# Rows of x transposed by block loads and VectorE in place of TensorE, and loops with hinted back branches

### Which function is being tuned?

```python
def similarity_layer(h, mask, W_lang, W_grav, W_V, W_O, gate, log_sigma):
    z_l, z_g, v = h @ W_lang.T, h @ W_grav.T, h @ W_V.T
    zn  = z_l / maximum(norm(z_l), EPS)
    A_l = maximum(zn @ zn.T, 0) * not_eye
    sq  = sum(z_g * z_g, -1, keepdims=True)
    d2  = maximum(sq + sq.T - 2 * z_g @ z_g.T, 0)
    A_g = exp(-d2 / (2 * sigma * sigma)) * not_eye
    K   = w_l * row_stochastic(A_l, mask) + (1 - w_l) * row_stochastic(A_g, mask)
    return (K @ v) @ W_O.T
x = layernorm(x + similarity_layer(x, adj, ...))    # twice, with weights of its own each time
```

### What does the change do?

x is loaded in 32x32 blocks: within each quarter of 32 partitions and each chunk of 128 features, a partition holds 32 features of one row per block, in runs of 128 bytes. VectorE turns each 32x32 block around in place, after which x_tr holds x with the features on the partitions. ScalarE and VectorE then split x_tr from SBUF into xT2, and the items t0 to t3 leave TensorE's order and the PSUM ring. The two first block transposes of a turn stand ahead of the first diagonal on VectorE, the two others behind it. The next load waits until the low parts are written. The loops of all engines are made with a hint on the branch back. The diff, cut to its core:

```diff
+def hinted_loop(nc, engine, start, end):
+
+    return nc.Fori(start, end, engines=bass.OrderedEngineSet([engine.engine]), hint_back_edge=True)
...
+BLOCK = 32
+
+
+def pair_blocks(out, pair, b, quarter):
+
+    return out.rearrange("(g s) (i b) (t q a) -> g q b t (s i) a", s=b, b=BLOCK, q=P // BLOCK, a=BLOCK)[pair, quarter]
...
-        self.x_tr = sb("x_tr", [P, self.BATCHES * C // P, D])
+        self.x_tr = sb("x_tr", [P, D // P, self.BATCHES * C])
...
+    def load_blocks(self, sp, pair):
+        for quarter in range(P // BLOCK):
+            rows = slice(BLOCK * quarter, BLOCK * (quarter + 1))
+            sp.dma_start(self.x_tr[rows].rearrange("p t (i a) -> p t i a", a=BLOCK),
+                         pair_blocks(self.out, pair, self.BATCHES, quarter)).then_inc(self.xtr_loaded, 16)
...
-            with engine.Fori(2, BATCH // 2 - 1) as half:
+            with hinted_loop(nc, engine, 2, BATCH // 2 - 1) as half:
...
-FULL = ("t0", "t1", "t2", "r0", "t3", "v0", "r1", "v1", "h0", "v2", "v3", "h1",
+FULL = ("r0", "v0", "r1", "v1", "h0", "v2", "v3", "h1",
...
-                with engine.Fori(layer * PAIRS // 2, (layer + 1) * PAIRS // 2 - 1) as two:
+                with hinted_loop(nc, engine, layer * PAIRS // 2, (layer + 1) * PAIRS // 2 - 1) as two:
...
-                    sp.wait_ge(ring_free, order.filled("t3"))
-                    sp.dma_start(x_tr[:], pair_rows(following)).then_inc(xtr_loaded, 16)
+                    sp.wait_ge(xT_ready, ND * u + 2 * ND)
+                    operands.load_blocks(sp, following)
...
+            def x_high(u, par, t):
+
+                act.wait_ge(xT_raw, ND * u + ND + t + 1)
+                nc.scalar.activation(xT2[1 - par][:, HI, t], x_tr[:, t], ACT.Copy).then_inc(xT_hi, 1)
...
+                x_highs(0)
                 halves_out(0, 0)
-                highs("t0")
+                x_highs(1)
                 halves_out(0, 1)
-                highs("t1", "t2")
+                x_highs(2)
                 halves_out(1, 0)
                 exps(0)
-                highs("t3")
+                x_highs(3)
                 halves_out(1, 1)
...
+            def x_transposed(u, par, t):
+
+                dve.wait_ge(xtr_loaded, BLOCK_LOADS * u + 2 * BLOCK_LOADS)
+                nc.vector.transpose(x_tr[:, t], x_tr[:, t]).then_inc(xT_raw, 1)
+
+            def x_low(u, par, t):
+
+                dve.wait_ge(xT_hi, ND * u + ND + t + 1)
+                nc.vector.tensor_tensor(xT2[1 - par][:, LO, t], x_tr[:, t], xT2[1 - par][:, HI, t].bitcast(F32),
+                                        ALU.subtract).then_inc(xT_ready, 1)
...
+                x_transposes(0, 1)
                 diagonals(0, 0)
-                lows("t0")
+                x_transposes(2, 3)
+                x_lows(0)
                 diagonals(0, 1)
                 squares(0)
-                lows("t1", "t2")
+                x_lows(1, 2)
                 diagonals(1, 0)
                 cosines(0)
-                lows("t3")
+                x_lows(3)
                 gaussians(0)
...
-            def transpose_x(order, name):
-                bank, t = claim(order, name), int(name[1])
-                for i in range(BC):
-                    ins = nc.tensor.transpose(ring[:, bank, i * P:(i + 1) * P], x_tr[:, i, t * P:(t + 1) * P], ident[:])
-                ins.then_inc(ring_full, 1)
...
+                            if name == "l0":
+                                pe.wait_ge(xT_ready, ND * u + 2 * ND)
                             projection(order, name, par)
...
                 half_gram(0, 0)
-                x_chunks(0)
                 half_gram(0, 1)
-                x_chunks(1, 2)
                 half_gram(1, 0)
                 column_norms(0)
                 add_transposed(0)
-                x_chunks(3)
                 half_gram(1, 1)
```

More of the change, by code:

```diff
@@ L89, in load @@
         if first:
-            sp.dma_start(self.x_tr[:], pair_chunks(self.out, 0, self.BATCHES)).then_inc(self.xtr_loaded, 16)
+            self.load_blocks(sp, 0)
             self.load_z(sp, 0)
@@ L264, in _ @@
                 load_x(n + 3)
-            with sp.Fori(3, BATCH - 3) as n:
+            with hinted_loop(nc, sp, 3, BATCH - 3) as n:
                 load_residual(n)
@@ L726 @@
 BANKS = 4
-OPENING = ("a0", "a1", "a2", "a3", "t0", "t1", "t2", "t3", "b0", "b1", "b2", "b3",
+OPENING = ("a0", "a1", "a2", "a3", "b0", "b1", "b2", "b3",
            "l0", "l2", "l1", "l3", "g0", "g2", "g1", "g3")
 ATTEND = ("r0", "v0", "r1", "v1", "h0", "v2", "v3", "h1")
-FULL = ("t0", "t1", "t2", "r0", "t3", "v0", "r1", "v1", "h0", "v2", "v3", "h1",
+FULL = ("r0", "v0", "r1", "v1", "h0", "v2", "v3", "h1",
         "k0", "l0", "k1", "l2", "k2", "l1", "k3", "l3", "g0", "g2", "g1", "g3")
-TURNOVER = ("t0", "t1", "t2", "r0", "t3", "v0", "r1", "v1", "h0", "v2", "v3", "h1",
+TURNOVER = ("r0", "v0", "r1", "v1", "h0", "v2", "v3", "h1",
             "a0", "a1", "a2", "a3", "b0", "b1", "b2", "b3",
@@ L840, in kernel_similarity_layers @@
         first_vo = sem("first_vo")
+        xT_raw = sem("xT_raw")
+        xT_hi = sem("xT_hi")
+        xT_ready = sem("xT_ready")
         gram_full = sem("gram_full")
@@ L866, in kernel_similarity_layers @@
         START = 1
+        BLOCK_LOADS = 16 * (P // BLOCK)
         LAST = PAIRS - 1
@@ L886, in target @@
             i = int(name[1])
-            if name[0] == "t":
-                return xT2[1 - par][:, HI, i], xT2[1 - par][:, LO, i]
             if name[0] in "lg":
@@ L900, in _ @@
         def _(sp):
-            sp.wait_ge(ring_free, FIRST.filled("t3"))
-            sp.dma_start(x_tr[:], pair_rows(1)).then_inc(xtr_loaded, 16)
+            sp.wait_ge(xT_ready, ND)
+            operands.load_blocks(sp, 1)
             sp.wait_ge(ring_free, FIRST.filled("b3"))
@@ L924, in _ @@
                 more = layer < LAYERS - 1
-                with sp.Fori(0, PAIRS - 2) as pair:
+                with hinted_loop(nc, sp, 0, PAIRS - 2) as pair:
                     step(layer * PAIRS + pair, pair, pair + 2, FULL, layer)
@@ L929, in _ @@
             sp.wait_ge(y_stored, START + 16 * B * LAYERS * PAIRS)
-            sp.wait_ge(xtr_loaded, 16 * LAYERS * PAIRS)
+            sp.wait_ge(xtr_loaded, BLOCK_LOADS * LAYERS * PAIRS)
         @block.gpsimd
@@ L936, in _ @@
             nc.gpsimd.memset(unread[:], 0.0).then_inc(y_stored, START)
-            with pool.Fori(0, LAYERS * PAIRS) as u:
+            with hinted_loop(nc, pool, 0, LAYERS * PAIRS) as u:
                 for b in range(B):
@@ L969, in layer_scalars @@
                 nc.scalar.activation(inv_s2[:], small[:, 1:2], ACT.Exp, scale=-2.0).then_inc(scalar_exp, 1)
+            def x_high(u, par, t):
+                act.wait_ge(xT_raw, ND * u + ND + t + 1)
+                nc.scalar.activation(xT2[1 - par][:, HI, t], x_tr[:, t], ACT.Copy).then_inc(xT_hi, 1)
             layer_scalars(0)
+            for t in range(ND):
+                x_high(-1, 1, t)
             act.wait_ge(wvo_full, 1)
@@ L1009, in normalise, with x_highs @@
                                              scale=rstd[:, i:i + 1]).then_inc(y_ready, 1)
+                def x_highs(*chunks):
+                    if "l0" in names:
+                        for t in chunks:
+                            x_high(u, par, t)
+                x_highs(0)
                 halves_out(0, 0)
-                highs("t0")
+                x_highs(1)
                 halves_out(0, 1)
-                highs("t1", "t2")
+                x_highs(2)
                 halves_out(1, 0)
                 exps(0)
-                highs("t3")
+                x_highs(3)
                 halves_out(1, 1)
@@ L1080, in layer_scalars @@
                 nc.vector.tensor_copy(small[:, 5:6], inv_s2[:]).then_inc(coef_ready, 1)
+            def x_transposed(u, par, t):
[5 more added lines that the diff above has]
+                                        ALU.subtract).then_inc(xT_ready, 1)
             dve.wait_ge(consts_loaded, 48)
             layer_scalars(0)
+            for t in range(ND):
+                x_transposed(-1, 1, t)
             for c in range(NC):
@@ L1091, in _ @@
                                     ALU.subtract).then_inc(first_vo, 1)
+            for t in range(ND):
+                x_low(-1, 1, t)
             for name in OPENING:
@@ L1196, in row_moments, with x_transposes, x_lows @@
                     nc.vector.tensor_scalar(nmean[:, of], mv[:, of, 0], -1.0, None, ALU.mult).then_inc(ve_ready, 1)
+                def x_transposes(*chunks):
+                    if "l0" in names:
+                        for t in chunks:
+                            x_transposed(u, par, t)
+                def x_lows(*chunks):
+                    if "l0" in names:
+                        for t in chunks:
+                            x_low(u, par, t)
+                x_transposes(0, 1)
                 diagonals(0, 0)
-                lows("t0")
+                x_transposes(2, 3)
+                x_lows(0)
                 diagonals(0, 1)
```

(9 more changed lines are left out.)

### What does the profiler show before the change?

How to read it: one execution, slowest core, us unless ns; L and a number is a source line. 1 busy time by engine, 2 the same in 40 slices (tenths; PEclk the granted TensorE clock), 3 DMA queues, 4 the chain that set the end, 5 groups by cost and what they waited for, 6 DMA issues and landing times.

```text
span 2024.0 us, 33916 instructions
## 1 busy us (share of the span) xinstructions
PE 1976.0 (98%) x10560; PEld 1671.2 (83%) x10560; DVE 1361.4 (67%) x4168; ACT 930.8 (46%) x1898; POOL 469.6 (23%) x493
## 2 busy tenths in 40 slices
PE   6999999999999999999999999999999999999998
PEld 5888888886888888888888888788888888888886
DVE  6888888886566666666666665566666656666665
ACT  4777777775333343333333433333334334333333
POOL 4877878783000000000000000000000000000000
PEclk9999999999999999999999999999999999999999
DMA  2223333352311212112111121211121221121111
GB/s 85 105 101 117 104 114 104 114 189 87 104 63 62 73 68 81 68 62 83 62 62 62 64 71 54 104 63 63 62 73 62 74 82 62 63 82 63 62 42 63
DMA packets 82900, 161.04 MB, mean 80 GB/s; under 512 B 4203, under 2 KB 4971, under 8 KB 82828
## 3 DMA queue, kind: packets, MB, share of 16 engines
q1 hardware_dynamic: 82828, 160.26, 22.7%
HBM read 109.91 MB, written 50.33 MB: 79 GB/s over the span
## 4 chain that ended last, share of the span: by engine, by line
issue 70%; POOL 5%; POOLq 0%; ACT 0%; ACTq 0%
POOL l_rstd L945 2%; POOL l_rn L941 2%; POOL l_nmr L947 0%; POOLq L937 0%; POOLq L944 0%; POOLq L946 0%; POOLq L940 0%; ACT l_s L1008 0%; ACTq L775 0%; POOL l_expo L934 0%; POOL l_unread L936 0%; POOLq L113 0%
## 5 line engine op out<-in xcount | busy, mean ns | idle before, releaser
L1308 PE MATMUL wide<-l_uT,l_xT 128*128 128x512 f32 x1536 | 380.1, 397 | 0.0
L1248 PE MATMUL l_ring<-l_wvo,l_xT 128*128 128x512 f32 x1536 | 371.2, 394 | 0.0
L1248 PEld LDWEIGHTS l_ring<-l_wvo,l_xT 128*128 128x128 f32 x1536 | 283.8, 188 | 56.4
L1308 PEld LDWEIGHTS wide<-l_uT,l_xT 128*128 128x128 f32 x1536 | 281.6, 188 | 55.7 <-issue 0.5
L1048 DVE TENSOR_TENSOR l_uT<-l_ring,l_uT 128x512 fp32r<-128x512 f32 x256 | 177.0, 691 | 206.7 <-ACT l_uT L954 206.0
L954 ACT ACTIVATE l_uT<-l_ring 128x512 fp32r<-128x512 f32 x256 | 152.5, 596 | 329.7 <-PE l_ring L1248 329.7
L1248 PE MATMUL l_ring<-l_xT,l_wl 128*128 128x512 f32 x960 | 238.9, 390 | 0.0
L1248 PE MATMUL l_ring<-l_xT,l_wg 128*128 128x512 f32 x960 | 222.8, 389 | 0.0
L945 POOL TENSOR_TENSOR l_rstd<-l_ve,l_expo 128x2 f32<-128x2 f32 x64 | 44.1, 690 | 757.3 <-DVE l_nmean L1196 757.3
L1248 PEld LDWEIGHTS l_ring<-l_xT,l_wl 128*128 128x128 f32 x960 | 180.3, 188 | 38.3
L1248 PEld LDWEIGHTS l_ring<-l_xT,l_wg 128*128 128x128 f32 x960 | 180.2, 188 | 37.4
(11 more groups left out here) (139 smaller groups left out, 3016.4 us busy)
## 6 DMA issues: line engine op xcount, KB each, us to landing
l_x_tr<-out_x SPq DMA_DIRECT2D x32, 1024.0 KB, 5.4
l_x_res<-out_x SPq DMA_DIRECT2D x32, 1024.0 KB, 5.4
out_x<-l_s SPq DMA_DIRECT2D x64, 512.0 KB, 2.8
a_x_in<-in_x SPq DMA_DIRECT2D x32, 512.0 KB, 3.3
a_x_res<-in_x SPq DMA_DIRECT2D x32, 512.0 KB, 3.3
out_x<-a_yout SPq DMA_DIRECT2D x32, 512.0 KB, 2.8
l_stage_a<-in_wl SPq DMA_DIRECT2D x2, 1024.0 KB, 7.8
l_stage_b<-in_wg SPq DMA_DIRECT2D x2, 1024.0 KB, 10.9
```

Source lines behind the costliest of these rows:

```text
L1248: ins = nc.tensor.matmul(ring[:, bank], lhs(l, k), rhs(r, k), start=(n == 0), stop=(n == 3 * len(ks) - 1))
L1308: ins = nc.tensor.matmul(gram[:, i], xT2[par][:, l, k, i * P:(i + 1) * P], uT2[:, r, k, :, b * C:(b + 1) * C], start=(n == 0), stop=(n == ...
```

### How fast was the old version?

| what | value |
|---|---|
| median of 3 runs | 2026.19 us |
| profiled execution: its own time, its span | 2025.83 us, 2024.0 us |
| TensorE matmuls, busy | 1976.0 us (98%), 10560 instructions |
| VectorE, busy | 1361.4 us (67%) |
| ScalarE, busy | 930.8 us (46%) |
| mean granted TensorE clock | 0.997 |
| 512 transposes of x_tr on TensorE | 71.3 us busy, mean 272 ns of one |
| load of x_tr, 1024 KB, median from issue to landing | 5.4 us |
| DMA packets in all | 82,900 |

### Did it help?

Change in run time: -2.6%.

The changed kernel takes 1972.92 us (median, 1971.18 to 1974.56) where the kernel before takes 2025.86 us beside it: a ratio of 0.9738, 95% interval 0.9721 to 0.9754, or 53 us less. The forecast was 1974 us.

What follows compares the result with a forecast made beforehand. TensorE was taken to bound the similarity layers: 1.71 us less a turn, 53 us in 31 turns, about one more in the opening, about 1 us taken off for stalls, giving 1974 us, range 1963 to 1992.

Steps and rivals of the forecast that it cites:

- The main cause: Two similarity layers: TensorE's matmuls follow without a gap, so taking sixteen transposes out of a turn saves its time.
- The size of a turn's loss: Similarity layers: each turn but the last loses 1.71 us on TensorE, 53 us in 31 turns.
- 0.22 us for the two Gram products: TensorE's turn: a Gram product behind transposes takes 2.84 us, not 2.73 us; this 0.11 us goes twice.
- The third group of four: TensorE's turn: the last four transposes, taken to cost 0.35 us like the first four.
- The doubt: Load of x: 1 MB in 128-byte runs, sixteen times the packets; estimate 10 to 25 us, some 32 us available.
- the bound: Load of x: 8,192 packets on 16 engines at 89 ns each bound it at about 45 us.
- The strongest way to slower: Load of x: short packets cost like long ones, turns grow about 11 us, kernel about 2370 us; slower overall 0.14.
- as was assumed: VectorE: four block transposes a turn, near 0.69 us each if they cost what a 128x512 pass costs.
- the 1 us that was taken off for stalls in the turns: Whole forecast: about 1 us deducted from the gain for stalls.
- the step that failed: Loops' branches back: neighbouring turns begin alike on TensorE, so no back-edge cost was seen and hints were given nothing.
- one microsecond off it: Opening, before the turns: about one microsecond less.

### Why the prediction came out right, and which of its steps did not

The kernel ended at 1972.92 us where 1974 us was forecast. The main cause is the one that was named: TensorE is never idle within a turn of the similarity layers, and each turn loses sixteen transposes, 1.84 us (45.83 to 43.99 us), which is 57 us in 31 turns. With sixteen transposes put back on TensorE, which nothing reads, the turns took 45.83 us again and the kernel 2031.19 us.

**The size of a turn's loss.** The prediction took 1.71 us, from starts in TensorE's timeline: 1.49 us for the transposes and 0.22 us for the two Gram products that run slower behind them. The traces give 1.37 us up to the column norms (9.53 to 8.16 us), 0.43 us from there to the last Gram product (1.44 to 1.01 us), and 0.04 us in that product (2.86 to 2.82 us). The third group of four was the term that was too small: it was put at 0.35 us like the first, and its removal gave 0.47 us. The lines of the kernel before behind those three Gram products:

```profile
1044.15 0.38 PE L1332 MATMUL l_ring<-ident,l_rn 128*128 128x128 f32 x2
...
1045.24 0.60 PE L1256 MATMUL l_ring<-ident,l_x_tr 128*128 128x128 f32 x4
1045.59 3.02 PE L1308 MATMUL wide<-l_uT,l_xT 128*128 128x512 f32 x12
1048.45 2.88 PE L1248 MATMUL l_ring<-l_wvo,l_xT 128*128 128x512 f32 x12
```

The profile's 71.3 us of busy time for all 512 transposes would have been too much.

**The loads.** The doubt was whether 262,144 packets of 128 bytes arrive in time; 10 to 25 us a load was the estimate, 45 us the bound. A load was in place after some 8 us, with 25 us to spare. Against the kernel with the old load and all else alike, the queue's share of 16 engines rose from 23.2% to 28.4%, or by 1,640 us of an engine's time. The 16,384 long packets which went away had cost about 88 ns each (the queue's time over its packets), so by this estimate a short one costs near 12 ns; the trace's own records of the packets of 128 bytes average 12.9 ns. The strongest way to slower, packets as dear short as long, was wrong.

**VectorE.** The block transposes cost 687 ns each, as was assumed, and stand where VectorE was idle. With old loads and no turning around at all the kernel took 1972.25 us: nothing of either cost shows, and the 1 us that was taken off for stalls in the turns was not needed. The Trainium skill (VectorE: DVE Perf Modes, "The three transpose paths") says that VectorE transposes 32x32 blocks only, each by itself. The change is built on that: its load puts each block in its place, in runs of 128 bytes, and VectorE turns the blocks in 128 passes of 128x512 elements. No run here tries a larger block.

**The hints: the step that failed.** The prediction gave them nothing, because the turns on both sides of a boundary began alike on TensorE; the turns that it looked at lie in the first layer, where the kernel before shows no pause. On the kernel before that holds: hints alone took 2029.22 us against 2027.38 us. In the changed kernel it is wrong by 73.8 us: without hints it took 2046.75 us, slower than the kernel before. That the forecast held in spite of this step is luck: it counted the hints as nothing, and the change happened to contain the one that it needed. Without the hints VectorE pauses at each of the twelve branches back, by 4.32 to 7.04 us, and TensorE waits 50.8 us for the column norms. The kernel before had such pauses as well, all in the second layer: 21.0 us in five, and a sixth of 4.63 us that its profile puts down to the Gram product. They stood where VectorE waited for the first Gram product anyway, and a turn lost some 0.45 us by one (0.24 to 0.85 us). The five in its profile:

```profile
DVE l_picked L1110 <- issue: 21.0, 5, 4.3
```

The change takes that slack away twice: TensorE reaches the column norms 8.16 us after the head of a turn and no longer 9.53 us, and 2.6 us of block transposes stand ahead of the second diagonal. Without hints, and with the old load and no turning around, the pauses were as long (66.5 us in all, against 67.9 us), TensorE's waits only 24.8 us, and the kernel took 2007.51 us: 39.2 us of the harm come from the block transposes behind the pause, if the load adds nothing, as it did not with hints. With the hint on VectorE's two loops of turns alone the kernel took 1969.74 us and all turns 43.98 or 43.99 us, so it is the branch back of those loops that counts. Part of the harm is TensorE's clock. For the same 10,048 matmuls TensorE was busy 1944.5 us without hints and 1916.2 us with them, so of the 76.3 us by which the span grew 28.3 us are slower work and 48.0 us idle time. In the changed kernel without hints the granted clock averaged 0.85 over the head of a turn of the second layer, where TensorE had stood idle 5.13 us, and just behind that wait it was 0.50, the lower of the clock's two levels (1.2 GHz). The two rows, in the columns stretch, length, busy time of TensorE, weight loads, VectorE, ScalarE and GpSimd with instruction counts, granted clock, DMA share and GB/s:

```profile
1389.00:1412.00 23.00, 17.87 (x77) 14.78 (x76) 12.32 (x48) 7.13 (x16) 1.77 (x2) 0.85 0.33 76
1402.00:1405.00 3.00, 3.00 (x12) 2.85 (x13) 1.74 (x7) 1.32 (x4) 0.00 (x0) 0.50 0.00 0
```

The pause has the look of a fetch of instructions. One instruction queue moved 79 packets without hints, 20 with them and 20 with the hint on VectorE's loops of turns alone. Eighteen of these packets lie in the pauses: one in each of the six of the first layer (4.32 to 4.75 us), two in each of the six of the second (6.46 to 7.04 us), and VectorE went on 1.7 to 2.0 us after the last of them started. The Trainium skill (Runtime: NRT & Kernel Launch, "Instruction fetch mechanics") says that a taken branch whose target is not in the engine's window of instructions has to wait for a DMA fetch of it. The packets in the pauses agree with that; no run here moved or delayed the fetch alone. The kernel before fits too: from 600 to 1140 us, in its first layer, that queue moved no packet, and from 1340 to 1880 us, in its second, 31. Why its first layer needed none was not settled.

**The opening.** The prediction took one microsecond off it for the transposes that go; the first Gram product started 4.63 us later instead. Near the end of the first stage VectorE pauses 3.23 us, which it did not do before, and TensorE waits up to 4.0 us for a_hop where the longest such wait was 1.5 us, so the products of the weight halves begin 3.57 us later. TensorE's lines of these products, before and then after:

```profile
497.24 8.91 PE L1267 MATMUL l_ring<-l_stage_a 128*128 128x128 f32 x40 [0.99 <-PEq L113]
...
508.14 8.91 PE L1267 MATMUL l_ring<-l_stage_b 128*128 128x128 f32 x40
```

```profile
500.81 8.91 PE L1322 MATMUL l_ring<-l_stage_a 128*128 128x128 f32 x40 [1.02 <-PEq L132]
512.79 8.91 PE L1322 MATMUL l_ring<-l_stage_b 128*128 128x128 f32 x40 [3.08 <-DVE l_wl L1093]
```

With the hint on VectorE's loops of turns alone the pause was gone and these products began 3.11 us earlier, so the pause belongs to the hints of the other loops; the first Gram product came only 1.60 us earlier there, as TensorE's granted clock was 0.53 from 509.7 to 513.0 us. The other 1.08 us come between the two products: sixteen transposes stood there before, and TensorE now waits 3.08 us for VectorE's weight halves. With the old load and no turning around 2.25 us of that wait were left, so most of it is not the block transposes; the splits of x on ScalarE and VectorE, which now stand ahead of the weight halves, are the likely rest, but no run took them out.

**The sum.** The prediction's terms add up to 53 us less, which is 1973 us and not 1974. By the spans, it was -54.6 us: 57.0 us from 31 turns, about 3 us from the second layer's turns being even, and 5.4 us given back in the opening and at the change of layers. The turns gave more than was forecast and the opening took some back; the two nearly cancel, so it is partly luck that the total ended so near.

### What carries over to other kernels?

Work taken off an engine that never idles came back in full here, and start-to-start times in the timeline gave its size better than busy time did. Before work is put at the head of a loop's body, look at what that engine does at the branch back: a pause that was hidden under a wait becomes the critical path once the wait is gone, and a hint on that one loop may be the condition for the whole gain. Hints have a price elsewhere (here a pause of some 3 us in the first stage), so hint the loop whose pause shows.

### What did the runs show of the hardware?

In the changed kernel each of the twelve branches back without a hint stopped VectorE for 4.3 to 7.0 us, with one or two packets of the instruction queue in the pause; with the hint what was left at that place was 0.2 us in all. In the kernel before only the second layer showed such pauses (4.0 to 4.6 us). TensorE, ScalarE, GpSimd and SyncE went back without a hint at no cost that a turn showed. Packets of 128 bytes into SBUF took near 13 ns of a DMA engine's time each, where packets of mostly 2 KB took about 88 ns. Behind the waits of 3.2 and 5.1 us in two turns without hints TensorE's next matmuls were slower: eight transposes took 1.91 us for 1.04 us, and twelve Gram matmuls 3.39 and 4.57 us for 2.98 us; behind the wait of 5.1 us the granted clock was 0.50. Behind the wait of 3.08 us in the changed kernel's opening it stayed at 1.00.
